# Attention with a router and experts on one core: another stage order, the bf16 split on VectorE alone, tiles of 128 rows, and two heads in one PSUM bank

## The chip, the cores and the metric

One core of one Trainium2 chip runs the whole program; the other cores are idle. The metric is the device time of one execution in microseconds, the median of the runs. The profile is of one further execution. Engines: PE (TensorE), PEld (its weight load), DVE (VectorE), ACT (ScalarE), POOL (GpSimd), SP (SyncE, which only issues DMAs here).

## What is computed

Four sequences of 1024 tokens with 128 features pass through attention with 16 heads of 8 features, a ReLU feed-forward, a layer norm, then a mixture of eight experts (two per token) with one shared expert, and a last layer norm:

```python
def _L0_attn_ref(x, ln1_w, Wq, Wk, Wv, rel_bias, scale, Wo, ln2_w, W1, W2):
    xn = _rms_norm(x, ln1_w)
    q, k, v = (xn @ Wq), (xn @ Wk), (xn @ Wv)       # each to (B, S, 16, 8)
    q, k = _normalize_kq(q), _normalize_kq(k)
    attn = (einsum('bqhd,bkhd->bhqk', q, k) + bias) * scale
    attn = softmax(where(causal, attn, -1000000.0))  # keys strictly before the query
    y = einsum('bhqk,bkhd->bqhd', attn, v) @ Wo + x
    return relu(_rms_norm(y, ln2_w) @ W1) @ W2 + y
def _L0_ffn_ref(x, ...):
    gates = ...                                      # top 2 of softmax(x @ w_router.T)
    acc = gelu(x @ Ws1.T + bs1) @ Ws2.T + bs2        # shared expert
    y = gelu(x @ W1[e].T + b1[e]) @ W2[e].T + b2[e]  # eight experts, 128 to 512 to 128
    return SCALE * (acc + sum over e of y * gates)
x = _layernorm(x + _L0_attn_ref(x, ...))
x = _layernorm(x + _L0_ffn_ref(x, ...))
```

Here `...` stands for what is left out.

## The kernel before, in words

**Rounds.** Work on a sequence has three parts: a (norm, q/k/v projections, normalising q and k, splitting them), b (attention), c (output projection, feed-forward, norm, router, scatter of the token rows to the experts' regions in DRAM). The program runs them as a pipeline: `round_(v, a, b, c)` does b of sequence v, a of v+1 and c of v-1, on every engine in program order. Round -1 has only a, round 0 a and b, rounds 1 and 2 all three, round 3 b and c, round 4 only c together with a part of the shared expert.

**Blocks.** Attention of one sequence is 48 blocks (`BLOCKS`): four quads g of four heads, for each two chunks qc of 512 queries, and in each the key tiles j of 128 keys that can be seen (4 for the first chunk, 8 for the second). `first_col` leaves out the queries before the key tile, so a block is 512, 384, 256 or 128 queries wide. For each block PE makes four score matmuls, one a head, each into its own PSUM bank of four (`scores`); DVE adds the relative bias where the key is near the query (`near`, 9 of 12 blocks); ACT takes the exponential into one of eight slots (`exponentials`); PE multiplies by the values a block later (`pv`). A score of block i waits until the exponential that last used its bank is done, and PE takes its queue in order, so whatever stands in PE's queue between two blocks delays the next block's scores.

**The order of the rest.** The table `STAGES` says after which block each piece of a and c is put into every engine's queue. This table is what the change rewrites. The a pieces that matter here: `qk_square`, `qk_ss`, `qk_rs` (Newton steps for the reciprocal root, DVE), `qk_n` (DVE), and the split: a float32 q or k is written as a sum of three bf16 parts, laid out in 64 slots per head. Before, DVE split q (`q_part`, three pieces a half sequence) while POOL split k (`k_parts`). Then `stack` n (16 of them) transposes a pair of heads on PE, and ACT (q) or DVE (k) copies it out. Stacks 12 to 15 are carried into the next round, and 4 to 15 into round 0.

**The experts.** After the last scatter, the token rows lie in DRAM sorted by expert, padded to whole tiles of 256 rows, 40 tiles. DVE plans which expert each tile has; SP writes pad rows; then a loop runs over tiles: SP loads the rows (`load_tile`, eight buffers), PE transposes them (`expert_xt`) and makes the hidden layer (`expert_hidden`), ACT the GELU (`expert_gelu`), PE the output (`expert_out`), DVE scales it by the gate (`expert_y`), POOL scatters it back to DRAM by an indirect DMA for each 128 rows. DVE also copies the tile's expert weights out of the eight experts' weights (`expert_weights`). A buffer may be loaded again once its scatter has landed. The final part adds the two picks, takes the last norm and stores.

Of the kernel before, what the change touches and what calls it, by code (L numbers as in the profile page):

```python
# [14 lines left out]
P = 128  # L15
# [49 lines left out]
def later(b):  # L65
# [4 lines left out]
IS_NEAR = [near_cols(qc, j)[0] < near_cols(qc, j)[1] for _, qc, j in BLOCKS for _ in range(GROUP)]  # L70
# [16 lines left out]
    (22, "qk_n", 1), (22, "k_parts", 1), (23, "q_part", 3), (24, "q_part", 4), (25, "q_part", 5),
    (17, "v_mean", 0),
    (23, "v", 0), (28, "v", 1), (38, "v", 2),
    *[(27 + i, "stack", i) for i in range(4)],  # L90
    *[(32 + i, "stack", 4 + i) for i in range(4)],
    *[(38 + i, "stack", 8 + i) for i in range(4)],
    (3, "o_t", 0), (4, "o_t", 1), (5, "y", 0), (6, "y", 1),
    (7, "y_square", 0), (8, "y_var", 0), (9, "y_norm", 0), (10, "y_t", 0), (11, "y_t", 1),
    *[(12 + c, "h", c) for c in range(FC)],
    *[(16 + t, "z", t) for t in range(CT)],
    *[(20 + c, "h", FC + c) for c in range(FC)],
    *[(24 + t, "z", CT + t) for t in range(CT)],
    (28, "centre", 0), (29, "c_square", 0), (30, "c_var", 0), (31, "x1", 0),
    (33, "x1_t", 0), (34, "x1_t", 1), (35, "logits", 0),  # L100
    (36, "shift_logits", 0), (37, "route", 0), (38, "route", 1), (39, "rank", 0),
    (40, "place", 0), (41, "gates_t", 0), (42, "gates_t", 1), (43, "b2", 0), (44, "b2", 1),
    (43, "scatter", 0), (47, "stored", 0),
# [3 lines left out]
SHARED_EARLY = [(2, "hidden", 0), (7, "out", 0), (8, "add", 0), (8, "hidden", 1), (28, "out", 1), (28, "add", 1),  # L107
                (29, "hidden", 2), (31, "out", 2), (31, "add", 2), (37, "hidden", 3), (39, "out", 3), (40, "add", 3),
                (40, "hidden", 4), (44, "out", 4), (44, "add", 4)]
NEARLY = len(SHARED_EARLY) // 3  # L110
# [9 lines left out]

A_USES = [(s, n) for row in ORDER for s, n in row if s in ("x_t", "qkv", "v_mean", "stack")]
A_USES += [("stack", n) for row in ORDER for s, n in row if s == "carry_stack"]
A_USE = {u: i for i, u in enumerate(A_USES)}
NA_USE = len(A_USES)

CARRIED_FIRST = range(GROUP, 2 * PAIRS)


def carried(v, n):

    if later(v):
        return [n]
# [1389 lines left out]
```

## Time and profile before

| | us |
|---|---|
| median of 3 runs (lowest to highest) | 938.01 (935.02 to 939.41) |
| time of the profiled execution | 934.25 |
| its span, first to last instruction | 932.4 |
| PE busy in the span | 747.2 (80%) |
| DVE busy | 546.9 (59%) |
| ACT busy | 509.6 (55%) |
| POOL busy | 367.0 (39%) |

The profiled execution took 934.25 us, 1.85 us more than its span. A view of stretches gives, for each stretch of the span: its length, then the busy time of PE, PEld, DVE, ACT and POOL with the number of their instructions in brackets, then the granted TensorE clock as a share of 2.4 GHz, the DMA share and GB/s. A view of the chain that ended last gives start, length and what it was. A timeline row gives start, length, engine, line, operation, output and inputs, and how often; in square brackets the idle time of the engine before it and who ended it. A view by line gives busy time and mean nanoseconds, then the idle time before.

### The profile page before, as it was taken

How to read it: one execution, taken by the hardware profiler on the slowest of the kernel's cores; microseconds unless marked ns; L12 is line 12 of the kernel's file. 1: busy time of each engine (PE TensorE's matmuls, PEld its weight loads, DVE VectorE, ACT ScalarE, POOL GpSimd, SP SyncE). 2: the span in 40 equal slices, each digit the busy share in tenths (PEclk: the TensorE clock that was granted, in tenths of full speed). 3: DMA queues.
4: the chain of work that ended last, by engine and by line, in shares of the span. 5: the costliest groups of instructions: out<-in, count | busy, mean ns of one | idle time of the engine just before them, and what ended most of it. 6: DMA issues, size and time to landing. Idle time of an engine off the chain costs nothing.

```text
span 932.4 us, 16784 instructions
## 1 busy us (share of the span) xinstructions
PE 747.2 (80%) x5139; PEld 405.1 (43%) x5139; DVE 546.9 (59%) x1410; ACT 509.6 (55%) x1204; POOL 367.0 (39%) x276
## 2 busy tenths in 40 slices
PE   3406986898996988998899899998888899999900
PEld 2203321233341443433433333325566699999900
DVE  3773389656488775478866555654144144444445
ACT  1104764778855667784477787765243344444405
POOL 4471135310544416344543320325145055555554
PEclk9856787799998989998899999979999999999955
DMA  6960000000000001000000300003001322222172
GB/s 173 97 164 1 1 1 1 1 2 1 1 2 1 2 1 47 5 1 1 1 2 24 115 1 1 2 15 122 1 4 49 90 72 68 68 71 77 42 191 90
DMA packets 43298, 37.49 MB, mean 40 GB/s; under 512 B 6247, under 2 KB 38290, under 8 KB 43058
## 3 DMA queue, kind: packets, MB, share of 16 engines
q1 hardware_dynamic: 38214, 26.79, 12.3%
q0 software_dynamic: 4608, 9.51, 3.1%
q8 instruction: 39, 0.64, 0.3%
q14 instruction: 41, 0.34, 0.1%
q10 hardware_dynamic: 396, 0.22, 0.1%
HBM read 21.76 MB, written 16.88 MB: 41 GB/s over the span
## 4 chain that ended last, share of the span: by engine, by line
PE 52%; DVE 20%; ACT 10%; issue 8%; POOL 5%; DMA 2%; SPq 1%; DVEq 0%; ACTq 0%; POOLq 0%
PE ps L537 11%; PE ps L523 8%; PE ps L737 8%; PE ps L727 7%; ACT probs L813 7%; DVE ps L1190 5%; PE ps L580 3%; DVE qk_n L1135 2%; PE ps L609 2%; PE ps L615 2%; DVE q_mem L1129 2%; PE ps L547 2%; PE ps L563 2%; POOL rows L989 2%; PE ps L720 1%
## 5 line engine op out<-in xcount | busy, mean ns | idle before, releaser
L813 ACT ACTIVATE probs<-ps 128x512 f32<-128x512 f32 (+4 forms) x768 | 322.4, 509 | 120.5 <-DVE ps L1190 78.8
L1190 DVE TENSOR_TENSOR ps<-ps,bias_near 128x256 f32<-128x256 f32 (+1 forms) x576 | 183.5, 381 | 95.8 <-PE ps L523 91.5
L523 PE MATMUL ps<-qt_mem,kt_mem 64*128 64x512 bf16 (+3 forms) x768 | 164.6, 354 | 56.1 <-ACT probs L813 40.4
L537 PE MATMUL ps<-probs,v_one 128*9 128x512 f32 (+3 forms) x1536 | 177.3, 536 | 0.5 <-ACT probs L813 0.5
L523 PEld LDWEIGHTS ps<-qt_mem,kt_mem 64*128 64x128 bf16 x768 | 46.2, 94 | 186.2 <-ACT probs L813 158.2
L1022 POOL DMA_INDIRECT picked<-kt_mem,qt_mem x80 | 79.1, 989 | 93.1 <-DVE kt_mem L1410 79.5
L849 ACT ACTIVATE k_mem<-ps,k_mem 128x256 f32<-128x256 f32 x160 | 67.1, 470 | 86.7 <-PE ps L727 85.7
L989 POOL DMA_INDIRECT rows<-stage,idx x64 | 61.8, 966 | 79.2 <-DVE idx L1286 60.9
L884 POOL TENSOR_TENSOR k_mem<-qk_n,ones_f 128x1024 bf16<-128x1024 f32 (+1 forms) x24 | 61.0, 2542 | 65.4 <-DVE qk_n L1113 64.2
L1410 DVE TENSOR_SCALAR kt_mem<-ps,qt_mem 128x128 f32<-128x128 f32 x80 | 24.4, 347 | 71.2 <-PE ps L737 71.2
L776 ACT COPY qt_mem<-ps 128x1024 bf16<-128x1024 bf16 x32 | 32.6, 1018 | 55.6 <-PE ps L580 55.5
L580 PE MATMUL ps<-id_b,k_mem 128*128 128x128 bf16 x256 | 23.0, 242 | 39.4 <-POOL k_mem L884 33.3
L537 PEld LDWEIGHTS ps<-probs,v_one 128*9 128x9 f32 x1536 | 23.1, 89 | 49.5 <-issue 43.6
L798 ACT ACTIVATE probs<-ps,s_b 128x512 f32<-128x512 f32 x32 | 21.7, 687 | 41.9 <-PE ps L659 41.9
L580 PEld LDWEIGHTS ps<-id_b,k_mem 128*128 128x128 bf16 x256 | 17.3, 109 | 56.0 <-issue 42.5
L968 POOL TENSOR_TENSOR y<-c_work 128x1024 f32<-128x1024 f32 x4 | 7.6, 1892 | 85.1 <-DVE c_work L1238 85.1
L1145 DVE COPY kt_mem<-ps 128x1024 bf16<-128x1024 bf16 x32 | 22.0, 689 | 30.4 <-PE ps L580 30.2
L737 PEld LDWEIGHTS ps<-kt_mem,k_mem 128*128 128x128 f32 x320 | 38.9, 192 | 1.0
L737 PEld LDWEIGHTS ps<-probs,k_mem 128*128 128x128 f32 x320 | 38.7, 192 | 1.0
L737 PE MATMUL ps<-kt_mem,k_mem 128*128 128x128 f32 x320 | 39.0, 275 | 0.0
L737 PE MATMUL ps<-probs,k_mem 128*128 128x128 f32 x320 | 38.8, 275 | 0.0
L924 POOL TENSOR_TENSOR a_work<-qkv 128x1024 f32<-128x1024 f32 x8 | 15.5, 1938 | 57.4 <-ACT qkv L774 55.7
(192 smaller groups left out, 1193.5 us busy)
## 6 DMA issues: line engine op xcount, KB each, us to landing
qt_mem<-rows SPq DMA_DIRECT2D x40, 130.0 KB, 2.2
bias_line<-y SPq DMA_DIRECT2D x1, 3072.0 KB, 34.4
xs<-in_x SPq DMA_DIRECT2D x4, 512.0 KB, 6.5
bias_near<-bias_line SPq DMA_DIRECT2D x1, 2048.0 KB, 8.3
q_mem<-in_moe_w SPq DMA_DIRECT2D x1, 2048.0 KB, 8.4
bias_near<-in_moe_w SPq DMA_DIRECT2D x1, 2048.0 KB, 10.8
qt_mem<-picked SPq DMA_DIRECT2D x4, 512.0 KB, 7.0
kt_mem<-picked SPq DMA_DIRECT2D x4, 512.0 KB, 7.2
```

Source lines behind the costliest of these rows:

```text
L523: nc.tensor.matmul(ps[:, BANK_SCORES + s % SCORE_SLOTS, lo:CHUNK], k_t[part, pair, P * j:P * (j + 1)], q_t[part, pair, CHUNK * qc + lo:CHU ...
L537: mm = nc.tensor.matmul(ps[32 * h:32 * h + HD + 1, BANK_O, lo:CHUNK], v_one[:, j, GROUP * g + h, :], probs[:, (GROUP * i + h) % PROB_SLOTS ...
L580: last = nc.tensor.transpose(bank[:, P * t:P * (t + 1)], src[:, t, 2 * pair:2 * pair + 2, :].rearrange("p h s -> p (h s)"), id_b[:])
L727: mm = nc.tensor.matmul(ps[:, 2 * (k % 2) + c // 2, SLOTS * (c % 2):SLOTS * (c % 2 + 1)], x_w[k % WBUF][:, 0, P * c:P * (c + 1)], x_xt[:, ...
L737: last = nc.tensor.matmul(ps[:, 4 + k % 2, P * h:P * (h + 1)], x_h[:, k % 2, c, P * h:P * (h + 1)], x_w[k % WBUF][:, 1, E * c:E * (c + 1)] ...
L776: nc.scalar.copy(q_t[:, n // 2, :], bank.bitcast(BF16)).then_inc(a_free, 1)
L813: nc.scalar.activation(probs[:, slot, lo:CHUNK], ps[:, bank, lo:CHUNK], ACT.Exp).then_inc(exp_done, 1)
L849: nc.scalar.activation(x_h[:, k % 2, c, :], ps[:, 2 * (k % 2) + c // 2, SLOTS * (c % 2):SLOTS * (c % 2 + 1)], ACT.Gelu_apprx_tanh, bias=x_ ...
L884: return nc.gpsimd.tensor_tensor(dst, src, one.to_broadcast(shape), ALU.mult)
L989: nc.gpsimd.indirect_dma_start(out=rows, out_offset=bass.IndirectOffsetOnAxis(ap=idx[:, k, t:t + 1], axis=0), in_=stage[:, k, t, 0:ROW], i ...
L1022: nc.gpsimd.indirect_dma_start(out=picked, out_offset=bass.IndirectOffsetOnAxis(ap=x_rows[:, k, h, E:E + 1].bitcast(U32), axis=0), in_=x_y ...
L1190: nc.vector.tensor_tensor(bank, bank, bias_near[:, head, off:off + hi - lo], ALU.add).then_inc(near_added, 1)
```

## The change

Six things are changed at once.

1. `STAGES` has a new order. Stacks 4 to 15 of every sequence are carried into the next round, spread over its blocks 0 to 24; stacks 0 to 3 stand at blocks 43 to 45.
2. POOL's `k_parts` and DVE's `q_part` are gone; DVE's `split` does q and k together in five steps a half sequence: two copies of 1024 elements to bf16, one subtraction of 1024, two of 512, and four copies of 512 32-bit words.
3. Blocks of 256 or 128 queries put two heads side by side in one bank (`UNITS`): one addition and one exponential for the two. The near bias is 240 columns wide, not 256. The extra copy into the first column goes; a maximum with a tiny number before the reciprocal takes its place for the first chunk.
4. The line of biases is stored 16 times in DRAM rather than 128 times, and read by eight DMAs.
5. Tiles of the experts are 128 rows: 72 tiles with one transpose, 4+4 matmuls, 4 GELUs of 128 columns, one scale and one indirect DMA each; the weights and biases of an expert lie side by side and are copied by one instruction. PE transposes three tiles ahead and makes the hidden layer two ahead.
6. The shared expert's pieces in round 4 hang on stages, not on block numbers.

```diff
+def heads_of(qc, j):
+    return [(0, 2), (1, 3)] if CHUNK - first_col(qc, j) <= CHUNK // 2 else [(h,) for h in range(GROUP)]
...
-    (16, "qk_n", 0), (16, "k_parts", 0), (17, "q_part", 0), (18, "q_part", 1), (19, "q_part", 2),
+    (25, "h", 7), (25, "split", 0),
+    (27, "z", 5), (27, "split", 1), (27, "split", 2),
...
-SLOTS = 2 * P
+SLOTS = P
...
-                if s >= SCORE_SLOTS or later(b):
-                    pe.wait_ge(exp_done, NSTEP * b + s - SCORE_SLOTS + 1)
+                if at == 0 and (unit >= SCORE_SLOTS or later(b)):
+                    pe.wait_ge(exp_done, NUNIT * b + unit - SCORE_SLOTS + 1)
...
-                    for part in range(3):
-                        shape = [P, HALF * HEADS, len(range(part, PARTS, 3)), HD]
-                        copy = times_one(parts[:, :, part:PARTS:3, :], rest.unsqueeze(2).to_broadcast(shape), shape)
...
+                    if step in (0, 2):
...
+                        linked(nc.vector.tensor_copy(slots[:, :, :, step // 2, :], rest), link_a, bb)
+                    elif step == 1:
+                        linked(nc.vector.tensor_tensor(rest, rest, slots[:, :, :, 0, :], ALU.subtract), link_a, bb)
+                    elif step == 3:
+                        nc.vector.tensor_tensor(slots[:, 1, :, 6, :], rest[:, 1], slots[:, 1, :, 1, :], ALU.subtract)
+                        linked(nc.vector.tensor_tensor(slots[:, 0, :, 4, :], rest[:, 0], slots[:, 0, :, 1, :],
+                                                       ALU.subtract), link_a, bb)
+                    else:
+                        n_th = HALF * HEADS
+                        for low in (2, 4):
+                            nc.vector.tensor_copy(words[:, 1, :, low:low + 2, :], words[:, 1, :, 0:2, :])
+                        nc.vector.tensor_copy(words[:, 0, :, 2:6:3, :], words[:, 0, :, 1:5:3, :])
...
+            def expert_weights(e, k):
+                nc.vector.tensor_copy(x_w[k % WBUF].unsqueeze(1), all_w[:, bass.ds(e, 1), :]).then_inc(xw_copied, 1)
...
+                    if not final or k + 3 < XBUF:
+                        expert_xt(i + (k + 3) // XBUF, (k + 3) % XBUF)
                     if not final or k + 2 < XBUF:
-                        expert_xt(i + (k + 2) // XBUF, (k + 2) % XBUF)
-                    if not final or k + 1 < XBUF:
-                        expert_hidden(i + (k + 1) // XBUF, (k + 1) % XBUF)
+                        expert_hidden(i + (k + 2) // XBUF, (k + 2) % XBUF)
                     expert_out(i, k)
```

Three places in the queues follow. The first is DVE in round 0 around the split, before: blocks 17 to 19, where L1113 is `qk_n`, L1129 and L1135 the copies and subtractions of `q_part`, L1190 the additions of the bias.

```order
L1113 TENSOR_TENSOR qk_n<-qkv,qk_rs 128x512 x2
L1129 CAST q_mem<-qk_n 128x64x24
L1135 TENSOR_TENSOR qk_n<-qk_n,q_mem 128x512
L1141 TENSOR_SCALAR v_next<-ps 1x128
L1201 RECIPROCAL o_rd<-ps 128x16
L1204 TENSOR_TENSOR o_tok<-ps,o_rd 128x4x32
L1129 CAST q_mem<-qk_n 128x64x24
L1135 TENSOR_TENSOR qk_n<-qk_n,q_mem 128x512
L1081 TENSOR_REDUCE qk_ss<-a_work 128x128
L1083 TENSOR_SCALAR qk_ss<-qk_ss 128x128
L1190 TENSOR_TENSOR ps<-ps,bias_near 128x128 x4
```

After, DVE's first split of that round stands at blocks 25 to 31: L1159 to L1171 are `split`, L1230 an addition for one head, L1235 one for two heads.

```order
L1159 CAST mem<-qk_n 128x2x64x8
L1235 TENSOR_TENSOR ps<-ps,mem 128x2x240 x2
L1253 RECIPROCAL o_rd<-ps 128x16
L1256 TENSOR_TENSOR o_tok<-ps,o_rd 128x4x32
L1235 TENSOR_TENSOR ps<-ps,mem 128x256 x2
L1161 TENSOR_TENSOR qk_n<-qk_n,mem 128x1024
L1159 CAST mem<-qk_n 128x2x64x8
L1240 COPY o_s<-ps 128x512
L1163 TENSOR_TENSOR mem<-qk_n,mem 128x64x8
L1164 TENSOR_TENSOR mem<-qk_n,mem 128x64x8
L1178 TENSOR_SCALAR v_next<-ps 1x128
L1169 COPY mem<-mem 128x64x8 x2
```

The split no longer stands as one run ahead of a block of additions; between its steps additions are made, and its second part falls in blocks 28 to 30, which have none.

The second place is PE at the start of round 0, the first three blocks before (L580 a stack, L523 scores, L537 the product with the values).

```order
L523 MATMUL ps<-qt_mem,kt_mem 128x512 x4
L580 MATMUL ps<-id_b,k_mem 128x128 x8
L580 MATMUL ps<-id_b,q_mem 128x128 x8
L580 MATMUL ps<-id_b,k_mem 128x128 x8
L523 MATMUL ps<-qt_mem,kt_mem 128x384 x4
L537 MATMUL ps<-probs,v_one 9x512 x4
L580 MATMUL ps<-id_b,q_mem 128x128 x8
L580 MATMUL ps<-id_b,k_mem 128x128 x8
L580 MATMUL ps<-id_b,q_mem 128x128 x8
```

After, the same stretch of PE's queue (L629 a stack, L570 scores, L587 the product).

```order
L570 MATMUL ps<-qt_mem,kt_mem 128x512 x4
L629 MATMUL ps<-id_b,mem 128x128 x8
L570 MATMUL ps<-qt_mem,kt_mem 128x384 x4
L587 MATMUL ps<-probs,v_one 9x512 x4
L570 MATMUL ps<-qt_mem,kt_mem 128x256 x4
L587 MATMUL ps<-probs,v_one 9x384 x4
L629 MATMUL ps<-id_b,mem 128x128 x8
```

Each of the first four blocks had three stacks behind it; now blocks 0, 2, 3 and 4 have one.

The third place is DVE in the experts' loop, one tile before (L1404 copies the transposed rows out of PSUM, L1410 is `expert_y`, L1386 reads the tile's expert, L1387 to L1389 copy its weights).

```order
L1404 COPY k_mem<-ps 128x256
L1410 TENSOR_SCALAR kt_mem<-ps,qt_mem 128x128 x2
L1386 TENSOR_LOAD tab
L1386 ISA x2
L1387 ISA
L1387 COPY probs<-q_mem 128x512
L1388 REGISTER_ALU
L1388 COPY probs<-bias_near 128x512
```

One tile after (L1438 the copy of the weights, L1435 reads the next tile's expert, L1453 and L1458 as L1404 and L1410).

```order
L1438 COPY probs<-mem 128x1028
L1435 ISA
L1435 TENSOR_LOAD tab
L1435 ISA x2
L1453 COPY mem<-ps 128x128
L1458 TENSOR_SCALAR kt_mem<-ps,qt_mem 128x128
```

The read of the table now stands behind the copy that it no longer feeds, and one copy has taken the place of three.

## Rows read from the trace of the kernel before

**Rows 1.** Stretches: rounds 0, 1, 2 and 3.

```profile
75.10:222.00 146.90, 120.77 (x840) 41.34 (x839) 93.41 (x224) 96.01 (x231) 32.64 (x18) 0.81 0.00 1
222.00:370.00 148.00, 129.03 (x937) 53.23 (x940) 107.07 (x273) 99.63 (x245) 61.75 (x41) 0.93 0.03 8
370.00:515.50 145.50, 130.22 (x948) 54.52 (x940) 106.91 (x272) 99.23 (x244) 63.04 (x43) 0.91 0.02 7
515.50:636.70 121.20, 111.40 (x800) 42.01 (x792) 71.01 (x219) 90.92 (x227) 33.95 (x27) 0.94 0.09 28
```

**Rows 2.** Blocks 17-18, 23-24 of rounds 1 and 3; blocks 0-3 of rounds 0, 1.

```profile
268.94:282.09 13.15, 10.18 (x78) 5.26 (x77) 12.66 (x14) 4.17 (x9) 10.75 (x5) 1.00 0.01 1
295.31:306.95 11.64, 7.78 (x41) 3.25 (x40) 11.32 (x14) 3.72 (x14) 11.33 (x7) 0.73 0.01 1
557.23:563.63 6.40, 6.30 (x50) 3.00 (x53) 0.94 (x4) 4.18 (x10) 0.00 (x0) 1.00 0.00 0
573.85:578.33 4.48, 4.17 (x33) 1.77 (x25) 3.23 (x11) 3.77 (x15) 0.00 (x0) 1.00 0.00 0
75.14:99.82 24.68, 17.11 (x142) 8.78 (x144) 10.03 (x24) 12.03 (x26) 0.62 (x1) 0.64 0.00 1
222.06:232.57 10.51, 8.71 (x88) 3.98 (x86) 8.55 (x25) 8.15 (x24) 0.79 (x2) 1.00 0.01 2
```

**Rows 3.** Timeline of round 1, blocks 17 and 18.

```profile
270.63 3.39 POOL L884 TENSOR_TENSOR k_mem<-qk_n,ones_f 128x1536 bf16<-128x1536 f32 x1 [5.79 <-DVE qk_n L1113]
271.45 3.12 DVE L1135 TENSOR_TENSOR qk_n<-qk_n,q_mem 128x512 f32<-128x512 f32 x1
```

**Rows 4.** Chain that ended last, in the set-up: start, length, what.

```profile
39.17 0.88 DVE q_mem L1129
...
50.31 0.41 DVE q_mem L1129
...
55.85 3.40 POOL k_mem L884
...
65.00 1.96 POOL k_mem L884
```

**Rows 5.** By line: a VectorE instruction with two operands of 512 columns.

```profile
L1113 DVE TENSOR_TENSOR qk_n<-qkv,qk_rs 128x512 f32<-128x512 f32 x16 | 11.0, 688 | 0.3
```

**Rows 6.** Timeline of round 3: exponentials in blocks 26 to 29.

```profile
582.06 1.39 ACT L813 ACTIVATE probs<-ps 128x256 f32<-128x256 f32 x4 [2.09 <-DVE ps L1190]
584.05 0.88 ACT L813 ACTIVATE probs<-ps 128x128 f32<-128x128 f32 x4 [0.60 <-DVE ps L1190]
585.73 4.03 ACT L813 ACTIVATE probs<-ps 128x512 f32<-128x512 f32 x8 [0.79 <-PE ps L523]
```

**Rows 7.** Chain that ended last, in the experts' loop and at its end.

```profile
732.74 2.26 DMA qt_mem<-rows
...
736.49 1.73 PE ps L727 x8
738.22 0.22 PE ps L720 x2
...
740.17 1.78 PE ps L737 x16
...
888.76 2.23 DMA picked<-kt_mem,qt_mem
```

**Rows 8.** Timeline of one tile of the experts' loop.

```profile
801.70 0.61 DVE L1410 TENSOR_SCALAR kt_mem<-ps,qt_mem 128x128 f32<-128x128 f32 x2 [1.73 <-PE ps L737]
802.55 0.43 DVE L1387 COPY probs<-q_mem 128x512 f32 x1 [0.24 <-issue]
803.10 1.05 POOL L1022 DMA_INDIRECT picked<-kt_mem,qt_mem  x1 [1.45 <-DVE kt_mem L1410]
803.82 4.18 SPq L454 DMA_DIRECT2D qt_mem<-rows  x2
804.45 0.96 POOL L1022 DMA_INDIRECT picked<-kt_mem,qt_mem  x1 [0.30 <-issue]
```

More of the change, by code:

```diff
@@ L87 @@
[L87 to L103, printed above, removed]
+    (0, "x_square", 0), (0, "carry_stack", 4),
@@ L104 @@
+    (37, "shift_logits", 0), (37, "split", 6), (37, "route", 0),
+    (39, "route", 1),
+    (40, "rank", 0), (40, "place", 0),
+    (41, "v", 2), (41, "place", 1), (41, "split", 7), (41, "split", 8), (41, "gates_t", 0), (41, "split", 9),
+    (42, "gates_t", 1),
+    (43, "stack", 0), (43, "b2", 0), (43, "stack", 1),
+    (44, "stack", 2), (44, "b2", 1),
+    (45, "scatter", 0), (45, "stack", 3),
+    (47, "stored", 0),
 ]
@@ L106 @@
 NEWTON = 3
[L107 to L110, printed above, removed]
+PE_SHARED = {("y", 1): [("out", 0), ("hidden", 1)], ("z", 7): [("out", 1), ("hidden", 2), ("out", 2)],
+             ("logits", 0): [("hidden", 3)], ("rank", 0): [("out", 3), ("hidden", 4)], ("b2", 0): [("out", 4)]}
+ACT_SHARED = {("y", 1): 1, ("z", 7): 2, ("route", 0): 3, ("rank", 0): 4}
+DVE_SHARED = {("y_var", 0): 0, ("centre", 0): 1, ("c_var", 0): 2, ("place", 1): 3, ("b2", 1): 4}
+NEARLY = 5
 NSHARED = ALL_TILES // CT
@@ L694, in round_ @@
                             c_stage(v - 1, name, n)
-                    for at_block, step, n in SHARED_EARLY:
-                        if not b and c and at_block == i and step != "add":
-                            shared(step, n)
+                        if c and not b:
+                            for step, chunk in PE_SHARED.get((name, n), ()):
+                                shared(step, chunk)
             round_(-1, True, False, False)
@@ L827, in round_ @@
                             c_stage(v - 1, name, n)
-                    for at_block, step, n in SHARED_EARLY:
-                        if not b and c and at_block == i:
-                            if step == "hidden":
-                                shared_gelu(n)
+                        if c and not b and (name, n) in ACT_SHARED:
+                            shared_gelu(ACT_SHARED[name, n])
             for dst, src in bias_loads:
@@ L1304, in round_ @@
                 for i in range(NBLK):
-                    for s in range(GROUP * i, GROUP * (i + 1)):
-                        if b and IS_NEAR[s]:
-                            near(v, s)
+                    for unit in range(UNITS_TO[i] - len(heads_of(*BLOCKS[i][1:])), UNITS_TO[i]):
+                        if b and IS_NEAR[unit]:
+                            near(v, unit)
                     if c and i == 0:
```

407 lines of the change are left out of this document (222 added, 185 removed).

## The prediction, made before the changed kernel had run

> **What bounds the kernel now.** I read the busy time of the engines by stretch first. The first exponential starts at 75.1; rounds 0 to 3 then take 146.9, 148.0, 145.5 and 121.2 us [rows 1], together 561.6 of the 932.4. No engine is full there: in round 1 PE is busy 129.0 of 148.0, DVE 107.1, ACT 99.6. So the rounds are bound by order: three engines in queues that wait for each other block by block. Round 3 has the same attention as round 1 and is 26.8 us shorter; it lacks stage a.
>
> Where the 26.8 sit shows in stretches of single blocks. Blocks 17 and 18 of round 1 take 13.15 us, 23 and 24 take 11.64; the same blocks of round 3 take 6.40 and 4.48 [rows 2]. That is 24.8 against 10.9, so 13.9 us a round. DVE is busy 12.66 of the 13.15 and ACT 4.17: ACT is starved, DVE is not working on the scores. The timeline says at what: a subtraction of 512 columns of the split, L1135, takes 3.12 us beside POOL's L884 of 3.39 [rows 3], while an instruction of that size with two operands takes 0.69 elsewhere [rows 5]. DVE waits for POOL inside its instruction, and the additions of the next block queue behind it.
>
> A second spot is the start of round 0: its first four blocks take 24.68 us, those of round 1 take 10.51 [rows 2]; twelve stacks stand there. A third is the set-up: the chain that ended last runs through the split, from 39.17 to 50.72 for the first half and from 55.85 to 66.96 for the second [rows 4].
>
> In the experts' loop PE does nothing but work: 1.73 for the hidden layer, 1.78 for the output and 0.22 for the transposes, 3.73 a tile and 149.2 for 40 [rows 7].
>
> **The change, part by part.** *The split.* After, DVE does per half two copies of 1024 to bf16, subtractions of 1024 and 2x512, and four copies of 512 words. A copy of 512 costs 0.43 [rows 8], so I put 0.7 for one of 1024. Two operands cost 0.69 for 512 [rows 5], at most 1.38 for 1024. Sum: 1.4 + 1.4 + 1.4 + 4x0.43 = 5.9 us; if the strided word copies went at 0.69 each, 7.0. I take 6, which is 12 a round. POOL's share goes, and with it what DVE waited for.
>
> In the set-up this replaces 11.55 + 11.11 us [rows 4] by 12, so a gain of 10.7. Against it, the second half of the first transposition now stands behind the set-up matmuls, which I put at 1.5 us. Net **-9** (bounds -11 and -6).
>
> In rounds 0 to 2 the 13.9 us go. The 12 us of DVE are hidden only where DVE has nothing to add: step 0, steps 1 and 2 at block 27, and steps at 34 and 37 stand among blocks with additions, the rest at 28 to 30 and 40 to 42. DVE was idle 41 us of round 1 [rows 1], so I leave 2 us unhidden: **-12** a round, **-36** (bounds -14 and -2 a round; the last if all 12 are exposed).
>
> *Stacks.* Round 0 loses what 12 stacks cost in its first four blocks, 24.68 - 10.51 = **-14**. Round 3 gets eight stacks more. Bunched they cost 14.2/12 = 1.2 us each; spread one a block I take 0.75, **+6** (0 to +10).
>
> *Two heads in one bank.* Four exponentials of 256 take 1.39 us, of 128 take 0.88, eight of 512 take 4.03 [rows 6]: 0.35, 0.22 and 0.50 each. Two of 256 become one of 512, a saving of 0.2; two of 128 become one of 256, 0.1. A round has 16 pairs of each: 4.8 us of ACT. DVE saves a fixed part 32 times. The same rows show ACT waiting 2.09 and 0.60 for DVE's addition ahead of these blocks, and with two units a block there are banks for a block ahead, so part of that wait goes too. Bounds 0 (PE covers all) and -10 (ACT's 4.8 and half of such waits); I take **-5** a round, **-20**.
>
> *The rest of the order.* PE is idle 19 us of round 1 and its clock is 0.93; in round 0 the clock is 0.81 [rows 1], that is, about 38% of the time at the lower level of 1.2 GHz. Fewer idle stretches leave less of both. Bounds 0 and -8 a round; I take -4 for rounds 0 to 2, **-12**.
>
> *Experts.* A tile has a transpose (0.11), eight PE instructions for the hidden layer and eight for the output. The output's 16 instructions of 128 columns take 1.78 [rows 7], with a weight load each, so eight take 0.89, and the hidden layer now has the same shape: 1.89 a tile. Does another engine or the chain take longer? DVE: a copy of 1028 (0.86 by twice 0.43), the transposed rows (under 0.43), the scale (0.35): 1.6. ACT: four GELUs of 128, 4x0.22 by the exponential, up to 1.4. POOL: its DMA starts 0.79 after DVE's last scale (802.31 to 803.10) and takes 1.05, so 1.84 a tile if every wait costs that; without a wait it is 0.96 + 0.30 = 1.26 [rows 8]. The way of a buffer round: scale 0.35, POOL 0.79, landing 2.3, SP's table read and issue about 0.9 (the scatter of 800.70 landed near 802.93, the load went out at 803.82 [rows 8]), landing 2.26 [rows 7]: 6.6 us. Between the end of a tile's output and the transpose that needs its buffer lie four tiles, 7.56 us. All fit, two barely. I take 1.92: 72x1.92 = 138.2, **-11** (bounds 1.89: -13; 2.1: +2).
>
> The tail from the last exponential to the first tile has the same pieces in the same order: 0.
>
> **Sum:** -9 - 36 - 14 + 6 - 20 - 12 - 11 = -96. From the profiled execution's 934.25 this gives 838. The median of the runs is 3.8 above that execution, so I say **840**.
>
> **The rivals.** *POOL becomes the bound of the experts' loop.* The copy of 1028 float32 columns stands once in each tile, and POOL's DMA must be issued in each. If the two exclude each other as L1135 and L884 do [rows 3], a tile costs 0.79 + 1.05 + 0.70 = 2.54, 72 of them 183: 45 more than forecast, **885**. Against it: before, POOL's 1.05 overlaps DVE's copies with no more than 0.1 lost on the 0.96 of the next [rows 8], and the copy would lie mostly ahead of the issue. The Trainium skill, "SBUF — State Buffer", section "SBUF: two separate sides", says that a VectorE copy float32 to float32 in SBUF locks GpSimd out of the ports that it needs to write the descriptors of a DMA issued on POOL. By that rule the loop would be the slower one of this rival; these rows show it only weakly.
>
> *The stalls move.* DVE now has all of the split, and PE takes its pieces of stages a and c in queue order. Where two pieces share one bank in one block (blocks 3, 28, 43) or DVE waits for ACT within a block (`shift_logits` and `route` at 37), a stall of 2 to 3 us comes up. If such places give back 12 us in each of rounds 0 to 2 and the pairs bring nothing, that is +36 + 20: **895**.
>
> *The tile's cost does not shrink with its rows.* This ends slower. A scatter, a load, a table read and their semaphores cost the same for 128 rows. If each buffer needs 13 us to come round, not 6.6, a tile takes 13/4 = 3.25, 72 take 234, and 838 + 96 = 934: no gain is left. At 3.73 a tile, as now, it is 268.6, so **968**. It decides from 3.25 a tile on. Against it: landings of 2.2 to 2.3 [rows 7].
>
> *The order does better.* If the split, the pairs and the rest of the order all come out at their lower bounds, that is -42, -40 and -24 in place of -36, -20 and -12, 38 less: **802**. For it speaks that PE and ACT both wait in the same stalls, so that one cause removed gives to both; against it PE's 111.4 busy of 121.2 in round 3 [rows 1], which leaves little to gain there.
>
> **How the numbers follow.** Forecast 0.62, better order 0.12, stalls move 0.10, POOL-bound 0.10, slower tile 0.06. The forecast's own range, from its bounds, is 820 to 865. Adding the better order on one side and most of the POOL case on the other, 810 to 880 leaves out about two in ten. A difference of 0.5% (4.7 us) is about what this measurement tells from none. Faster: 0.62 + 0.12 + 0.10 + 0.10 = 0.94, from which I take 0.03 for the slower tile's price being reached by several terms at once; no change 0.02; slower 0.07.
>
> **What would show it.** In the changed profile: first exponential near 66; no DVE instruction of the split above 1.5 us; rounds of about 112, 127, 125 and 122 us; PE near full in the experts' loop at 1.9 a tile with POOL's DMAs 1.9 apart and none above 1.1. I am wrong if a tile takes over 2.1 us, if POOL's remaining products still hold DVE's split up to 2 or 3 us, or if ACT waits on DVE in blocks 37 to 42 for more than the four blocks lost before.

## The result, and the profile after

The changed kernel takes 842.54 us, the median of 4 runs (840.96 to 843.20); the kernel before took 936.88 in the runs beside it. The ratio is 0.8985, with a 95% interval of 0.8958 to 0.9011. The profiled execution took 843.2 us, with a span of 841.4 and a granted clock of 0.922. The forecast was 840.

| stretch, us | before | forecast | after |
|---|---|---|---|
| up to the first exponential | 75.1 | 66 | 66.8 |
| round 0 | 146.9 | 112 | 107.5 |
| round 1 | 147.9 | 127 | 131.9 |
| round 2 | 145.6 | 125 | 126.5 |
| round 3 | 121.2 | 122 | 113.1 |
| last exponential to the first tile | 98.4 | 98.4 | 106.0 |
| experts, first transposition to last output | 150.2 | 139.2 | 143.6 |
| the rest | 47.1 | 47.1 | 45.9 |

The total agrees to 2.5 us, the lines do not: rounds 0 and 3 are better than forecast, round 1, the tail and the experts worse. In the stretches of the changed kernel the first four rows are the rounds, the next two are blocks 17-18 and 23-24 of round 1, the last is blocks 0 to 3 of round 0. They answer to [rows 1, 2].

```profile
66.84:174.38 107.54, 96.68 (x774) 31.39 (x774) 79.38 (x200) 88.04 (x178) 11.63 (x9) 0.96 0.00 1
174.38:306.25 131.87, 118.83 (x940) 50.48 (x940) 97.83 (x252) 95.86 (x195) 44.51 (x33) 0.94 0.03 10
306.25:432.73 126.48, 117.73 (x949) 49.83 (x948) 97.77 (x252) 95.88 (x196) 42.64 (x32) 0.94 0.03 8
432.73:545.87 113.14, 104.75 (x860) 42.73 (x856) 70.75 (x195) 90.20 (x183) 31.12 (x25) 0.97 0.03 10
...
216.12:222.88 6.76, 6.76 (x58) 3.04 (x58) 6.33 (x15) 5.50 (x11) 2.62 (x2) 1.00 0.01 2
234.76:239.58 4.82, 4.66 (x36) 1.57 (x34) 3.81 (x13) 4.55 (x9) 0.00 (x0) 1.00 0.00 0
...
66.84:75.44 8.60, 7.90 (x66) 2.76 (x66) 5.39 (x14) 6.42 (x14) 0.00 (x0) 0.75 0.00 0
```

The two pairs of blocks take 11.6 us, not 24.8, near the 10.9 of round 3 before, and the first four blocks of round 0 take 8.6, not 24.7. ACT, starved at 4.17 of 13.15 before, is busy 5.50 of 6.76. The split no longer stands in these blocks: its pieces are in blocks 25 to 41, which twelve stacks have left, and blocks 25 to 42 of round 1 take 50.1 us where they took 48.9. So the four blocks' gain is not given back there, though the split is not free in its new place either.

The timeline of round 1 in the changed kernel shows the split on DVE, and a neighbour of it:

```profile
244.30 1.22 DVE L1161 TENSOR_TENSOR qk_n<-qk_n,mem 128x1024 f32<-128x1024 f32 x1
245.55 0.69 DVE L1159 CAST mem<-qk_n 128x1024 bf16<-128x1024 f32 x1
...
251.98 0.74 DVE L1169 COPY mem<-mem 128x512 int32<-128x512 int32 x2
...
258.15 2.98 DVE L1138 TENSOR_TENSOR qk_n<-qkv,qk_rs 128x512 f32<-128x512 f32 x2
```

No piece of the split is above 1.4 us; L1135 of [rows 3] took 3.12. But of the two multiplications in the last row the first takes 0.68 and the second 2.38: it runs beside a product of POOL (L1002, 2.17 us, from 258.41) and is held by it, as the split was before. That is block 32, which takes 4.16 us in rounds 1 and 2 and 1.92 in round 3. The Trainium skill, "SBUF — State Buffer", section "Who interferes with whom", says that a VectorE instruction with two inputs in SBUF and a GpSimd instruction that reads SBUF exclude each other; this row agrees.

The chain that ended last, at the start of the tail, and SP's queue in the timeline there:

```profile
550.84 0.95 POOL rows L1017
551.80 0.30 issue
552.10 7.47 DMA rows<-stage,idx
...
559.75 1.90 POOL c_work L984
```

```profile
545.54 1.05 SPq L485 DMA_DIRECT2D mem<-in_moe_w  x2
546.64 6.64 SPq L485 DMA_DIRECT2D mem<-in_moe_b  x1
```

The last scatter of the third sequence goes out at 552.10 and is reported landed 7.47 us later; only then does POOL, which waits for it in `stored`, begin the square of the fourth sequence's rows (L984). Its input was there at 555.76. The three loads of expert weights, 4.2 MB, are issued from 545.54 on, as the last exponential runs (it ends at 545.87). Before, the square started 10.2 us after the last exponential, now 13.9, and the tail takes 7.6 us more. The kernel before was near the same stall: one load of 2.1 MB went out at 636.39, and the last scatter, issued at 640.79, landed 5.5 us later, 0.5 us ahead of the square's input. Now that scatter is issued 2.2 us later against the last exponential, and lands 2.0 us more slowly.

In the experts' loop the chain is PE alone, save at the ends of a pass of eight tiles:

```profile
715.76 0.11 PE ps L769
715.87 0.89 PE ps L775 x8
716.76 0.91 PE ps L783 x8
717.83 0.14 issue
718.09 0.30 DVEq L1435
718.43 0.19 DVEq L1435
718.95 0.31 DVEq L1435
719.29 0.19 DVEq L1435
719.59 0.30 DVE mem L1453
719.89 0.14 issue
720.02 1.13 PE ps L775 x8
```

A tile is 0.11 + 0.89 + 0.89 = 1.89, which answers to 0.22 + 1.73 + 1.78 in [rows 7]. At the end of a pass DVE's queue jumps, then reads the experts' numbers of two tiles from the table (L1435) before its copies go on, and PE waits for the transposed rows. Two intervals of the hidden layer are then 2.42 and 1.97 in place of 1.90, so a pass is 0.60 longer. That comes seven times, and once 0.28 at the loop's end: 4.5 of the 143.6.

```profile
718.83 0.73 DVE L1438 COPY qt_mem<-mem 128x1028 f32 x1 [0.79 <-issue]
718.83 0.96 POOL L1049 DMA_INDIRECT picked<-kt_mem,qt_mem  x1 [0.94 <-DVE kt_mem L1458]
```

These two rows of the loop's timeline bear on the rival in which POOL becomes the bound. A copy of 1028 columns and a DMA issued on POOL start together, and the DMA takes its usual 0.96. Nine of the 72 lie beside a copy for over 0.4 us: eight of them, which start within 0.04 us of the copy, take 0.957 or 0.958, like those beside none; the ninth starts 0.23 us into its copy and takes 1.30. So the rule of the prediction's rival, of the Trainium skill ("SBUF — State Buffer", section "SBUF: two separate sides"), is not what the eight show, while the ninth agrees with it in kind. As a price it does not matter here: POOL has 0.96 of work in 1.90.

### The profile page after: what moved, and what is told of

Its sections match the earlier page's. It is cut to its first block, busy times and chain, and to the rows that moved or that the text cites. A ratio compares the mean times of both kernels' runs of the same rounds, so it can differ in the third digit from the quotient of the medians.

```text
span 841.4 us, 16769 instructions
## 1 busy us (share of the span) xinstructions
PE 689.7 (82%) x5323; PEld 388.3 (46%) x5323; DVE 526.5 (63%) x1306; ACT 508.8 (60%) x1140; POOL 276.9 (33%) x228
## 4 chain that ended last, share of the span: by engine, by line
PE 57%; DVE 15%; ACT 11%; issue 7%; POOL 4%; DMA 4%; DVEq 1%; SPq 1%; ACTq 0%; POOLq 0%
PE ps L587 11%; ACT probs L860 8%; PE ps L570 8%; PE ps L775 6%; PE ps L783 6%; PE ps L664 4%; PE ps L658 3%; PE ps L629 3%; PE ps L715 3%; PE ps L613 2%; PE ps L708 2%; POOL rows L1017 2%; DVE ps L1230 2%; PE ps L597 2%; DVE ps L1235 1%
## 5 line engine op out<-in xcount | busy, mean ns | idle before, releaser
L860 ACT ACTIVATE probs<-ps 128x512 f32<-128x512 f32 (+2 forms) x640 | 308.5, 571 | 93.3 <-DVE ps L1230 37.8
L587 PE MATMUL ps<-probs,v_one 128*9 128x512 f32 (+3 forms) x1536 | 167.8, 510 | 22.5 <-ACT probs L860 22.0
L570 PE MATMUL ps<-qt_mem,kt_mem 64*128 64x512 bf16 (+3 forms) x768 | 131.4, 344 | 16.9 <-ACT probs L860 9.1
L1230 DVE TENSOR_TENSOR ps<-ps,mem 128x240 f32<-128x240 f32 (+1 forms) x320 | 101.8, 381 | 49.0 <-PE ps L570 47.5
L570 PEld LDWEIGHTS ps<-qt_mem,kt_mem 64*128 64x128 bf16 x768 | 35.4, 94 | 119.0 <-ACT probs L860 87.2
L1235 DVE TENSOR_TENSOR ps<-ps,mem 128x256 f32<-128x256 f32 (+1 forms) x128 | 63.6, 543 | 34.0 <-PE ps L570 33.3
L629 PE MATMUL ps<-id_b,mem 128*128 128x128 bf16 x512 | 42.0, 229 | 29.8 <-DVE mem L1171 25.9
L629 PEld LDWEIGHTS ps<-id_b,mem 128*128 128x128 bf16 x512 | 32.2, 102 | 61.0 <-DVE mem L1171 26.2
L587 PEld LDWEIGHTS ps<-probs,v_one 128*9 128x9 f32 x1536 | 23.1, 89 | 75.9 <-issue 41.3
L896 ACT ACTIVATE mem<-ps,kt_mem 128x128 f32<-128x128 f32 x144 | 41.0, 370 | 26.5 <-PE ps L775 26.5
L1458 DVE TENSOR_SCALAR kt_mem<-ps,qt_mem 128x128 f32<-128x128 f32 x72 | 25.2, 350 | 50.2 <-PE ps L783 50.2
L996 POOL TENSOR_TENSOR y<-c_work 128x1024 f32<-128x1024 f32 x4 | 10.2, 2549 | 136.1 <-DVE c_work L1290 136.1
L775 PE MATMUL ps<-mem,kt_mem 128*128 128x128 f32 x288 | 38.0, 275 | 0.0
L783 PE MATMUL ps<-kt_mem,mem 128*128 128x128 f32 x288 | 37.9, 275 | 0.0
L658 PE MATMUL ps<-c_t,w 128*128 128x512 f32 x64 | 35.6, 655 | 1.5 <-DVE y L1285 0.8
L664 PE MATMUL ps<-w,h_t 128*128 128x128 f32 x256 | 34.2, 283 | 1.4 <-ACT h_t L837 1.4
```

Of the source, the lines that this page charges most:

```text
L570: nc.tensor.matmul(ps[:, BANK_SCORES + unit % SCORE_SLOTS, cols], k_t[part, pair, P * j:P * (j + 1)], q_t[part, pair, CHUNK * qc + lo:CHUN ...
L587: mm = nc.tensor.matmul(ps[32 * h:32 * h + HD + 1, BANK_O, lo:CHUNK], v_one[:, j, GROUP * g + h, :], probs[:, unit % PROB_SLOTS, at:at + w ...
L629: last = nc.tensor.transpose(bank[:, P * t:P * (t + 1)], src[:, t, 2 * pair:2 * pair + 2, :].rearrange("p h s -> p (h s)"), id_b[:])
L658: nc.tensor.matmul(bank, w_1[:, P * c:P * (c + 1)], c_t[:, CHUNK * half:CHUNK * (half + 1)], start=True, stop=True).then_inc(c_full, 1)
L664: last = nc.tensor.matmul(tile_cols(bank, t), h_t[:, c, P * t:P * (t + 1)], w_2[:, c, :], start=(c == 0), stop=(c == FC - 1))
L775: last = nc.tensor.matmul(ps[:, k % HBUF, SLOTS * c:SLOTS * (c + 1)], x_w[k % WBUF][:, P * c:P * (c + 1)], x_xt[:, k % XTBUF, :], start=Tr ...
```

## Experiments

Twelve kernels ran; all times are medians, and the changed kernel's 842.5 is the mark unless another is named.

### The parts of the split, the stacks and the pairs

**The split alone.** On the kernel before:

```diff
-    (16, "qk_n", 0), (16, "k_parts", 0), (17, "q_part", 0), (18, "q_part", 1), (19, "q_part", 2),
+    (16, "qk_n", 0), (17, "q_part", 0), (18, "q_part", 1), (19, "q_part", 2),
...
-                    copy = nc.vector.tensor_copy(parts[:, :, 3 * part:3 * part + spots, :],
-                                                 rest.unsqueeze(2).to_broadcast([P, HALF * HEADS, spots, HD]))
...
+                    if part < 2:
...
+                        linked(nc.vector.tensor_copy(slots[:, :, :, part, :], rest), link_a, bb)
+                    if part == 0:
+                        linked(nc.vector.tensor_tensor(rest, rest, slots[:, :, :, 0, :], ALU.subtract), link_a, bb)
...
```

> The kernel before with one part of the change: the split of queries and keys runs in ten pieces on VectorE, at the blocks where its query part stood (17 to 19 and 23 to 25), and GpSimd's three copies a half are gone. Everything else is as before. Theory A, the prediction's: the form of the split is what starved ScalarE, so this alone brings the two terms of the split, the set-up (9) and most of 12 in each of rounds 0 to 2: 937 - 45 = 892 us, at least 900. No instruction of the split is above 1.4 us, and blocks 17, 18, 23 and 24 of round 1 take 14 us together, not 24.8. Theory B: the place decides. VectorE has 11 us of split a round in blocks that have additions too, so the four blocks still take 20 us, the rounds lose 5 each, and with the set-up it is 937 - 9 - 15 = 913 us.

Measured: 909.98 us, ratio 0.9732 (0.9695 to 0.977). The first exponential is at 68.8, and rounds 0 to 2 take 139.5, 140.0 and 138.4: 7.4, 7.9 and 7.2 less than before, not 12. The stretches of blocks 17-18 and of 23-24 in its round 1:

```profile
256.00:265.23 9.23, 9.23 (x70) 4.21 (x68) 7.31 (x15) 4.13 (x8) 0.00 (x0) 0.89 0.01 2
277.72:284.79 7.07, 5.35 (x37) 2.14 (x36) 6.75 (x15) 3.81 (x13) 1.03 (x1) 1.00 0.01 2
```

Together 16.3, between the two expectations; DVE is busy 14.06 of them and ACT 7.94. POOL no longer holds it, but DVE's own 5.6 us a half stand in front of the additions. In its set-up one copy of words took 2.1 us, so the bound of 1.4 did not hold everywhere. Theory B is the nearer one.

**The split's pieces together.** On the changed kernel:

```diff
-    (25, "h", 7), (25, "split", 0),
-    (26, "z", 4),
-    (27, "z", 5), (27, "split", 1), (27, "split", 2),
-    (28, "split", 3), (28, "z", 6), (28, "z", 7), (28, "centre", 0), (28, "v_mean", 0),
-    (29, "split", 4),
+    (25, "h", 7),
+    (26, "z", 4), (26, "split", 0), (26, "split", 1), (26, "split", 2), (26, "split", 3), (26, "split", 4),
+    (27, "z", 5),
+    (28, "z", 6), (28, "z", 7), (28, "centre", 0), (28, "v_mean", 0),
...
```

> The changed kernel, but the five pieces of each half of the split stand together, all of the first half in block 26 and all of the second in block 34, in place of one to three pieces in six blocks. Theory A, the prediction's: the place hides the split. A half is 5.6 us of VectorE; a block has some 2 us to spare, so each half shows 3 to 4 us: +7 a round in rounds 0 to 2, 842.5 + 21 = 863 us, and blocks 26 or 27 and 34 or 35 of round 1 grow by that. Theory B: the form of the split alone matters, and queues of three banks even out the rest: within 4 us of 842.5.

Measured: 874.87 us, ratio 0.9346 (0.9317 to 0.9375), 32 us slower. Its rounds (first four rows), and blocks 26 and 34 of round 1:

```profile
67.45:186.87 119.42, 99.92 (x774) 32.01 (x774) 79.84 (x200) 87.98 (x179) 11.63 (x9) 0.92 0.00 1
186.87:327.82 140.95, 124.99 (x941) 53.90 (x940) 98.27 (x252) 95.31 (x195) 42.68 (x33) 0.89 0.03 9
327.82:464.96 137.14, 122.76 (x949) 53.04 (x949) 98.31 (x252) 95.32 (x195) 41.44 (x32) 0.92 0.02 8
464.96:578.29 113.33, 104.94 (x860) 42.71 (x856) 70.81 (x195) 90.20 (x183) 30.86 (x25) 0.97 0.03 9
...
254.84:261.61 6.77, 3.21 (x30) 2.14 (x30) 6.60 (x14) 1.09 (x3) 0.00 (x0) 0.93 0.01 4
283.02:289.30 6.28, 4.92 (x30) 1.80 (x22) 6.14 (x12) 1.67 (x4) 0.00 (x0) 0.60 0.00 0
```

DVE does the same work (98 us in round 1), but in two blocks of over 6 us each, where ACT gets 1.1 and 1.7 us of work; the clock falls to 0.60 in the second. Rounds 0 to 2 lose 11.9, 9.1 and 10.7 us; round 3, which has no split, is the same. So the place of the pieces matters as well as their form. This place is not the old one, where a half stood in three blocks, so the 10.5 us a round (the mean) are not what the move from the old place gained.

**The stacks at the head of each round.**

```diff
     (0, "x_square", 0), (0, "carry_stack", 4),
-    (2, "carry_stack", 5),
+    (0, "carry_stack", 5),
...
-    (24, "qk_rs", 5), (24, "h", 6), (24, "carry_stack", 15),
+    (24, "qk_rs", 5), (24, "h", 6), (3, "carry_stack", 15),
```

> The changed kernel, but its twelve carried stacks stand three a block in blocks 0 to 3, where twelve stood in round 0 before, in all four rounds. Theory A: bunching is what costs. Twelve cost 14.2 us in four blocks, against 9 spread out (0.75 each, the prediction's price): 5 us a round more, 862 us, and blocks 0 to 3 take about 24 us. Theory B: spread stacks cost nothing, as they lie in TensorE's idle time: 14 a round more, 898 us. Theory C: a stack costs the same anywhere: 842.5.

Measured: 905.67 us, ratio 0.9656 (0.9613 to 0.9698). Rounds 0 to 3 take 123.2, 145.1, 145.5 and 130.4: 15.7, 13.2, 19.0 and 17.3 longer. Theory B is the nearest; the mean is 16.3 a round, above its 14. The spread stacks are not free: blocks 17 to 24, which hold seven of them, take 2.0 to 3.1 us longer in the changed kernel than in this one, 0.3 to 0.4 a stack. A lower clock comes with the bunch: 0.71 is granted in blocks 0 to 3 of round 1 here, 1.00 in the changed kernel.

**One bank a head.**

```diff
-    return [(0, 2), (1, 3)] if CHUNK - first_col(qc, j) <= CHUNK // 2 else [(h,) for h in range(GROUP)]
+    return [(h,) for h in range(GROUP)]
```

> The changed kernel, but each head has a PSUM bank, an addition and an exponential of its own in every block, as before. Theory A: the pairs are worth 5 us a round, as predicted, so the time is 842.5 + 20 = 862 us. Theory B: they are worth what rounds 0 and 3 came out better than forecast as well (4 and 9 us), so 10 a round: 882 us, and blocks of 256 and 128 queries of round 3 show ScalarE waiting for VectorE's addition. Theory C: TensorE covers both engines in these blocks, and the time stays within 3 us of 842.5.

Measured: 846.07 us, ratio 0.9044 (0.9011 to 0.9078; the changed kernel's interval ends where this one begins). The four rounds together take 480.3, the changed kernel's 479.0. Round 3 by line, first of this kernel, then of the changed one:

```profile
L860 ACT ACTIVATE probs<-ps 128x512 f32<-128x512 f32 (+3 forms) x192 | 79.8, 501 | 18.6 <-DVE ps L1230 15.1 <-PE ps L570 3.5
```

```profile
L860 ACT ACTIVATE probs<-ps 128x512 f32<-128x512 f32 (+2 forms) x160 | 77.4, 569 | 20.9 <-DVE ps L1235 9.4 <-DVE ps L1230 7.8 <-PE ps L570 3.4
```

The pairs save ACT 2.4 us of work, half of the 4.8 that I had counted, and ACT then waits 2.3 us longer: 98.4 and 98.3 in all. The stretch of blocks 21 to 23 of round 3 (384, 256 and 128 queries), first with pairs, then without:

```profile
482.74:490.14 7.40, 7.40 (x72) 3.33 (x64) 4.63 (x11) 5.67 (x11) 0.00 (x0) 1.00 0.01 2
```

```profile
483.70:491.11 7.41, 7.41 (x73) 3.34 (x65) 4.87 (x15) 5.83 (x16) 0.00 (x0) 1.00 0.01 2
```

PE is busy in every microsecond of them, and ACT's shorter work changes nothing. The eight such groups of round 3 take 49.0 us with pairs and 49.5 without; PE is busy 42.9 and 45.4 of them, so it does not cover all of the groups. Theory C, missed by half a microsecond: the median is 3.5 us longer, not at most 3.

**The store of biases.**

```diff
-REPEATS = 16
+REPEATS = P
```

> The changed kernel, but the line of biases is stored 128 times in DRAM and read back in one transfer, as before, in place of 16 times and eight transfers. Theory A: the split on VectorE made 6.3 of the 8.3 us that the first exponential comes earlier (75.1 to 66.8), and this store the other 2: the first exponential starts at 69, the time is 844.5 us. Theory B: the transfers end before the first addition needs them either way: the first exponential stays at 66 to 67.5.

Measured: 843.75 us, ratio 0.8996 (0.8946 to 0.9046), first exponential at 66.5. Theory B. Kernels with the same set-up had it at 66.3 to 68.0, so this term is no more than that spread.

### The tail

**Weights later, or the wait later.** One edit is on SP, the other on POOL:

```diff
             sp.wait_ge(near_added, NNEAR * BATCH)
+            sp.wait_ge(rows_stored, 16 * TOP_K * TILES * (BATCH - 1))
```

> The changed kernel, but the queue of SyncE waits for the scatter of the third sequence to land before it issues the three loads of expert weights, which after the change go out 0.1 us after the last exponential. Theory A: these 4.2 MB share the DMA engines with that scatter; without them its last rows land some 2.5 us after issue and not 7.5, GpSimd's first product of the tail starts as soon as its input is there (9.9 us after the last exponential, not 13.9), the TensorE stretch behind it keeps its clock, and the tail shortens by the 6.3 us by which its middle was late: 842.5 - 6 = 836 us. Theory B: a scatter of rows takes 7 us to report whatever else moves: the same within 2 us.

```diff
-                        if c:
+                        if c and not (name == "stored" and b and not a):
                             c_stage(v - 1, name, n)
+                        if c and not b and name == "y_norm":
+                            c_stage(v - 2, "stored", 0)
```

> The changed kernel, but GpSimd waits for the third sequence's scatter in the tail behind its second product (after the normalised rows), not ahead of the first. Theory A: only this wait in front of the square delays the tail; the square starts when its input is there, 4 us earlier, and with the TensorE clock that goes with it 6 us are gained: 836 us, as with the weights loaded late. Theory B: the tail is late for another reason, such as the load of 4.2 MB itself or the plan of 72 tiles: the same within 2 us.

Measured: 836.70 us, ratio 0.8928 (0.8909 to 0.8946), and 835.75, 0.8914 (0.8894 to 0.8933). The square with weights later, in the timeline, and then the stretch of 15 to 17 us from the normalised rows to the last product of the hidden layer, first of this kernel, then of the changed one:

```profile
554.10 1.89 POOL L985 TENSOR_TENSOR c_work<-y 128x1024 f32<-128x1024 f32 x1 [2.77 <-DVE y L1273]
```

```profile
561.20:575.94 14.74, 12.52 (x56) 7.05 (x56) 0.69 (x1) 5.26 (x9) 2.35 (x1) 1.00 0.38 129
```

```profile
566.82:584.04 17.22, 15.02 (x56) 8.45 (x56) 0.69 (x1) 5.35 (x9) 2.35 (x1) 0.83 0.01 1
```

POOL waits for its input, not for a DMA, and the square starts 10.0 us after the last exponential. The second effect is PE's: in the changed kernel it is idle 4.83 us ahead of this stretch, here 0.93, and the same 56 instructions are granted 0.83, partly the level of 1.2 GHz, and take 2.5 us more. The tail is 98.8 and 99.7 us in these kernels, 98.4 before, 106.0 in the changed one. Both theories A hold: either edit alone removes the stall.

### The loops

The experts' loop, written out on all five engines:

```diff
-            with pe.Fori(0, ETILES // XBUF - 1) as i:
+            for i in range(ETILES // XBUF - 1):
                 expert_tiles(i, False)
...
-            with dve.Fori(0, ETILES // XBUF - 1) as i:
+            for i in range(ETILES // XBUF - 1):
```

> The changed kernel, but the experts' loop of nine passes with eight tiles each is written out on all five engines. Theory A: the 0.6 us by which every eighth tile is longer (2.50 against 1.90) is the jump back of a loop; written out, all tiles take 1.90, eight times 0.6 are gained: 842.5 - 5 = 838 us. Theory B: it is the way of a buffer, which comes round every eighth tile: the same, and the long tile stays. Theory C: fetching a long program costs more than the jump: slower.

Measured: 837.11 us, ratio 0.8935 (0.8917 to 0.8952). The stretch of the experts takes 139.1 us, not 143.6; each pass now costs 0.12 more than eight plain tiles, not 0.60. The chain there is PE alone:

```profile
716.52 0.11 PE ps L769
716.63 1.01 PE ps L775 x8
717.65 0.89 PE ps L783 x8
718.54 0.11 PE ps L769
```

Theory A. The tail of this run was 3 us shorter (the square ends 13.5 us after the last exponential, not 15.8): the last scatter was issued 5.6 us after it, not 6.2, and landed in 5.9 us, not 7.5. The edit does not touch that place, so this part of the gain is put down to chance, not to the loop; that was not tried by itself.

The loop of rounds 1 and 2, written out on its four engines:

```diff
-            with pe.Fori(1, BATCH - 1) as v:
+            for v in range(1, BATCH - 1):
                 round_(v, True, True, True)
...
```

> The changed kernel, but rounds 1 and 2, a loop of two passes, are written out. Theory A: the 5.9 us of the last block of round 1 (1.7 in round 2, 0.7 in round 3) are the jump back, where five engines wait for their program and each other; 4 us are gained, 838.5 us. Theory B: the wait is one of data, an addition or a stack of the next round: the same.

Measured: 832.33 us, ratio 0.889 (0.8866 to 0.8913). The last block of round 1 takes 1.65 us, not 5.89; round 1 takes 125.1, not 131.9, and rounds 2 and 3 are the same within 1. In the chain of the changed kernel at this place PE waits for nothing that a trace shows:

```profile
300.59 0.62 PE ps L587 x8
301.21 3.87 issue
305.08 1.15 PE ps L570 x4
```

Theory A. The Trainium skill, "Runtime: NRT & Kernel Launch", section "Instruction fetch mechanics", says that a taken branch to a place outside what is already fetched stalls the engine until that page has come; the 3.87 us and their disappearance agree with it. The run does not part fetching from other costs of a loop, so that part of the cause is argued. Of the 6.8 us of round 1 this place is 4.2; the other 2.5 lie in its other blocks and were not traced to a cause. Another 3.4 us came in the tail, as in the run above.

### Two stages moved, and all together

```diff
-    (37, "shift_logits", 0), (37, "split", 6), (37, "route", 0),
+    (37, "shift_logits", 0), (37, "split", 6),
+    (38, "route", 0),
...
-    (32, "v", 1), (32, "qk_n", 1),
-    (34, "split", 5), (34, "x1", 0), (34, "x1_t", 0),
+    (32, "v", 1),
+    (34, "qk_n", 1), (34, "split", 5), (34, "x1", 0), (34, "x1_t", 0),
```

> The changed kernel with two stages moved: the first half of the routing from block 37 to 38, a block behind the exponential of the logits that it needs, and the second half's multiplication of queries and keys from block 32, where GpSimd is busy 4.0 us, to block 34. Theory A: both places are the stalls that are left. Block 37 (4.6 to 5.6 us a round) loses what VectorE waits there for ScalarE, about 1 us, and what stands behind it, block 32 of rounds 1 and 2 (4.16) loses the 1.7 us by which a multiplication of 0.69 takes 2.38 there: 3 us a round, 842.5 - 8 = 834 us. Theory B: the stalls move one block on, since VectorE has as much to do in blocks 34 and 38: within 3 us of 842.5.

Measured: 841.02 us, ratio 0.8958 (0.8922 to 0.8993). Theory B. Block 32 of round 1 falls from 4.16 to 1.93, as expected, and blocks 32 to 35 together take 8.6 us, not 11.8; but blocks 37 and 38 take more:

```profile
271.62:279.81 8.19, 4.83 (x38) 1.28 (x30) 6.60 (x22) 2.87 (x8) 0.00 (x0) 0.85 0.00 1
```

The same two blocks of the changed kernel:

```profile
272.14:279.13 6.99, 2.78 (x36) 0.89 (x28) 6.49 (x22) 2.86 (x7) 0.00 (x0) 1.00 0.00 1
```

DVE is busy 6.5 of 7.0: what fills block 37 is hardly a wait for ACT, but a dozen instructions of the routing, 0.17 to 0.23 us each, and a piece of the split of 1.22. A place a block later does not change that, and the rounds end 1.2 longer, 1.3 and 0.4 shorter, and 2.5 longer.

All of it (weights later, the wait later, both loops written out, the two stages moved), and the same with one bank a head:

```diff
+            sp.wait_ge(rows_stored, 16 * TOP_K * TILES * (BATCH - 1))
...
+            for v in range(1, BATCH - 1):
...
+            for i in range(ETILES // XBUF - 1):
...
+    (38, "route", 0),
```

> The changed kernel with all that the runs so far found: weights loaded behind the scatter, GpSimd's wait for it moved behind the second product, both loops written out, and the two stages moved as in the run beside it. Theory A: the gains lie in different stretches and add up: 6 (tail, both edits cure the same stall), 5 (experts), 7 to 10 (rounds), and what the moved stages bring: 842.5 - 23 = 820 us without the stages, 812 with 8 of theirs. Theory B: some of the gain is that of the program's fetch or of the clock, and comes once: 826 or more.

Measured: 824.78 us, ratio 0.8789 (0.8758 to 0.8821): the fastest kernel of this study, 18 us under the changed one. Rounds take 473.1, the tail 99.7, the experts 140.0: 6, 6 and 4 us less than in the changed kernel. This is between theory A's 820 (812 with the stages) and theory B's 826, nearer B. The gains of the tail come once, and the two loops' runs had part of them already.

> The same as the run of all edits together, but each head has its own bank, addition and exponential in every block. Theory A: in blocks of 256 and 128 queries TensorE is the last to be done, so ScalarE's and VectorE's shorter work is worth nothing there whatever else is mended: the same time within 4 us. Theory B: the pairs were worth nothing only because other stalls hid it; with these mended they bring the 5 us a round of the prediction, and this run is 15 to 20 us slower than the one beside it.

Measured: 828.75 us, ratio 0.8832 (0.8802 to 0.8862), with 475.3 us of rounds against 473.1. Theory A, at its edge: the pairs are worth 2 us in the rounds of the traces, 4 in the medians.

## Why the prediction came out, and which of its steps missed

Its total was right because misses of both signs cancel, which is luck. Its own sum, 838 and 3.8, makes 842, not the 840 that it says. By its own terms:

- **Set-up, -9:** measured -8.3. The split alone gives -6.3, the store of biases nothing beyond the spread; where the last 2 us come from was not tried.
- **Split, -36, bounds -14 and -2 a round:** not shown by itself. Its form alone gives 7.5 a round in the old places; what the new places add is open, as the run with the pieces together (10.5 a round) does not have the old places. If the two added up, it would be 18 a round, -54. The step took the stall of 13.9 us as POOL's and left 2 unhidden; the runs show that it was also DVE's own 5.6 us a half ahead of the additions.
- **Stacks, -14 and +6:** the first was near (15.7 when put back), but its working was wrong: the first four blocks of round 1, which it subtracts, hold four stacks themselves (`carry_stack` 12 to 15, 32 instructions of PE against 96 in round 0), so the 14.2 was the price of eight, 1.8 each and not 1.2. The +6 for eight more in round 3 was too much: blocks 17 to 24 of that round, which now hold seven, grew from 21.1 to 23.5 us, so 2.4, and round 3 came out at 113.1, not 122.
- **Two heads in a bank, -20:** the step that failed most. It counted ACT's 4.8 us a round and a part of its waits as time on the path, and took the middle of its bounds. Its bound of 0, "PE covers all", is nearly what happened: -1.3 and -2.3 in the rounds of the two pairs of kernels, 3.5 and 4.0 in the medians.
- **Rest of order, -12:** the rounds' -82.6 less the stacks' 15.7 and the pairs' 1.3 leaves -65.6 for the split and the rest together, where the prediction has -48; with 18 a round for the split the rest would be -11.6. It is a remainder and was not measured by itself; 8 us are in round 3, which has no split, spread over many blocks. It also holds parts of the change that have no term in the prediction and that no run took back, such as ACT's copies into the first column, 64 of 0.19 us in the kernel before, and the narrower near bias.
- **Round 1, 127:** 131.9, so 16.0 less than before, not 21. The 5 of the pairs did not come (without pairs the round takes 130.6). The jump back of the loop is hardly a part of the miss: it lies in the kernel before too, whose last block takes 4.80 in round 1 and 1.44 in round 2, against 5.89 and 1.66 now.
- **Experts, -11:** -6.6. The tile is 1.90, as worked out; what failed is the product 72 x 1.92, which has no term for the end of a pass, 4.5 us in all.
- **Tail, 0:** +7.6. The step said "the same pieces in the same order". It left out that the diff puts all three loads of weights at one moment, where one stood before, that the scatter ahead of it is issued 2.2 us later against the round, and that POOL waits for that scatter ahead of its first product.

Of the rivals, the slower tile (3.25 and more) and the POOL-bound loop (2.54) are excluded by 1.90. "The stalls move" holds in places: blocks 28, 32 and 37 of round 1 take 1.9, 0.9 and 0.8 us more than before, where it asked for 12 a round, and blocks 37 to 42 take 17.5 us where they took 18.8. "The order does better", 802, did not come in the total, though rounds 0 and 3 beat the forecast. Of the signs named, the rounds missed by 4.5, 4.9, 1.5 and 8.9 us, one of POOL's DMAs took 1.30 and not at most 1.1, and POOL's products did hold an instruction of DVE to 2.38, though next to the split and not in it.

## What to carry to other kernels

Time saved on an engine counts only in blocks where that engine is the last to finish: price it there, with the engine that covers it named, and put 0 where another is busy for the whole block. Work that cannot be made shorter can still be made cheap by spreading it: twelve stacks in four blocks cost 13 to 19 us more than over 25, where one costs 0.3 to 0.4. When a change shifts transfers, look at every wait that a shared queue holds at that moment, not only at the data path of the moved ones.

## What the runs showed of the hardware

- The jump back of a loop of long rounds costs 4.2 us on this path (a last block of 5.89 us, 1.65 with the loop written out), the one of eight expert tiles 0.5 us (0.60 and 0.12 a pass).
- A POOL DMA of 0.96 us beside a DVE copy of 0.7 that starts with it keeps its 0.96; one that began 0.23 us into such a copy took 1.30, and with the loop written out eight that began 0.39 us into one took 1.13 to 1.14.
- A wait of 4.83 us on PE, in place of 0.93, was followed by a stretch at a granted clock of 0.83 in place of 1.00, which cost 2.5 us in 17.
- The last scatter landed 2.4 us after its issue with no load beside it (weights later), 5.5 beside 2.1 MB of loads (the kernel before) and 7.5 beside 4.2 MB (the changed kernel).
